# Cross-attention and mixture-of-experts block: row sums by products of their own, the mask of the row scores added by VectorE, normalised rows on ScalarE

**Profile.** How to read it: one execution, slowest core, us unless ns; L and a number is a source line. 1 busy time by engine, 2 the same in 40 slices (tenths; PEclk the granted TensorE clock), 3 DMA queues, 4 the chain that set the end, 5 groups by cost and what they waited for, 6 DMA issues and landing times.

```text
span 301.6 us, 4719 instructions
## 1 busy us (share of the span) xinstructions
PE 217.3 (72%) x1472; PEld 141.9 (47%) x1472; DVE 214.2 (71%) x721; ACT 76.4 (25%) x160; POOL 93.7 (31%) x150
## 2 busy tenths in 40 slices
PE   1999879899899899898986893531121167999950
PEld 0856446465565564664744452330110044686830
DVE  4386487888998998879779949448899892027162
ACT  2113416153333261251531331000000003443200
POOL 2844010523622425216106104230000037224662
PEclk9999979999999999799998577555555555999995
DMA  7433100140420600400303004040002953301410
GB/s 221 118 108 88 26 0 2 37 127 3 139 58 0 195 3 0 141 0 19 122 3 130 9 3 139 0 139 1 0 1 73 380 162 91 99 21 53 121 45 27
DMA packets 19958, 21.92 MB, mean 73 GB/s; under 512 B 3902, under 2 KB 18492, under 8 KB 19932
## 3 DMA queue, kind: packets, MB, share of 16 engines
q1 hardware_dynamic: 17564, 17.15, 17.8%
q0 software_dynamic: 1136, 3.28, 3.6%
q10 hardware_dynamic: 1232, 1.18, 1.2%
HBM read 11.25 MB, written 10.35 MB: 72 GB/s over the span
## 4 chain that ended last, share of the span: by engine, by line
PE 42%; DVE 37%; issue 7%; POOL 6%; DMA 3%; ACT 2%; SPq 1%; DVEq 0%; POOLq 0%
PE bank_a L1227 16%; PE t_ps L1227 13%; PE n_ps L1227 8%; DVE junk L1069 5%; DVE recip_rows L827 4%; PE bank_b L1227 4%; DVE neg_max L794 3%; DVE z L863 3%; DVE k_quads L783 2%; DVE x L841 2%; DVE bn L846 2%; POOL out L534 2%; DMA bias_rows<-in_L_xattn_wv_bias 1%; DVE q_t L771 1%; ACT probs L614 1%
## 5 line engine op out<-in xcount | busy, mean ns | idle before, releaser
L614 ACT ACTIVATE probs<-t_ps 77x512 f32<-77x512 f32 x64 | 33.6, 592 | 44.8 <-PE t_ps L1227 44.8
L436 POOL TENSOR_TENSOR rs<-mv,eps 128x2 f32<-128x2 f32 x16 | 3.7, 229 | 107.3 <-DVE mv L853 64.4
L827 DVE RECIPROCAL recip_rows<-xe 128x256 f32<-128x256 f32 x16 | 27.9, 1744 | 0.0
L794 DVE TENSOR_REDUCE neg_max<-n_ps 128x8 f32<-128x616 f32 x30 | 23.7, 790 | 4.2 <-PE n_ps L1227 4.0
L1227 PE MATMUL n_ps<-k_quads,q_t 64*128 64x308 f32 x120 | 23.7, 471 | 0.5 <-DVE q_t L771 0.5
L1227 PE MATMUL t_ps<-addend_t,add_rows_of 125*77 125x256 bf16 x128 | 20.0, 308 | 1.9 <-ACT probs L614 1.4
L511 POOL DMA_INDIRECT xe<-z_table,source_row x6 | 6.3, 1053 | 47.4 <-DVE target_row L1162 46.2
L1227 PE MATMUL t_ps<-q_t,k_quads 32*77 32x256 f32 x256 | 20.9, 447 | 0.0
L1227 PE MATMUL t_ps<-xe_t,w_sb 128*128 128x320 f32 x64 | 19.7, 469 | 1.0 <-ACT xe_t L702 1.0
L1227 PE MATMUL n_ps<-counts,same_expert 128*128 128x3 bf16 x16 | 3.0, 186 | 22.5 <-DVE junk L1069 22.5
L1188 DVE TENSOR_TENSOR y_b<-n_ps,b_bc 128x256 f32<-128x256 f32 x4 | 1.7, 422 | 23.0 <-PE n_ps L1227 23.0
(11 more groups left out here) (271 smaller groups left out, 469.3 us busy)
## 6 DMA issues: line engine op xcount, KB each, us to landing
w_sb<-in_L_ffn_W SPq DMA_DIRECT2D x4, 1024.0 KB, 9.5
x_in<-in_x SPq DMA_DIRECT2D x8, 256.0 KB, 2.8
z_table<-z SPq DMA_DIRECT2D x8, 256.0 KB, 2.2
state_table<-z SPq DMA_DIRECT2D x8, 256.0 KB, 2.6
state_table<-x_beta SPq DMA_DIRECT2D x8, 256.0 KB, 2.8
out<-base SPq DMA_DIRECT2D x8, 256.0 KB, 3.0
state_table<-state_rows SPq DMA_DIRECT2D x1, 640.0 KB, 3.3
mask_in<-in_mask_BxSxS_ik SPq DMA_DIRECT2D x8, 77.0 KB, 3.1
```

The costliest lines, as they stand in the source:

```text
L614: nc.scalar.activation(probs[0:SK, g, j].rearrange("k s q -> k (s q)"), t_ps[0:SK, j], ACT.Exp).then_inc(e_exp, 1)
L794: V.tensor_reduce(neg_max[:, t, g], n_banks(b, k)[:, :, 0:J * SK].rearrange("p i (m k) -> p i m k", k=SK), AX.X, ALU.max, negate=True).the ...
L827: V.reciprocal(recip_rows[:], pv_sums[:, g, 1]).then_inc(s_recip, 1)
```

**Starting point.**

| | us |
|---|---|
| median of 3 runs | 301.69 |
| lowest and highest run | 300.77, 304.19 |
| the profiled execution's own time | 303.3 |
| its span in the trace | 301.6 |
| TensorE busy | 217.3 (72%) |
| VectorE busy | 214.2 (71%) |
| ScalarE busy | 76.4 (25%) |
| GpSimd busy | 93.7 (31%) |

**Reference program.**

```python
def _layernorm(x):                       # mean 0, variance 1, eps 1e-5
    ...
# attention (16 heads of 16), x: 8 x 256 x 256, ctx: 8 x 77 x 256
q = split_heads(query @ wq + bq)         # query = _layernorm(x)
k = split_heads(ctx @ wk + bk); v = split_heads(ctx @ wv + bv)
scores = einsum('bhqd,bhkd->bhqk', q, k) / sqrt(16)
scores = where(mask == 0, -1e9, scores)
x = x + (softmax(scores) @ v) @ wo + bo
# experts on z = _layernorm(x)
logits = z @ Wr + br                     # top 2 of 8, softmax of the two
# each expert takes its 320 best rows: gelu(xe @ W1 + b1) @ W2 + b2, weighted, added back
out = layernorm(out + z) * gamma + beta
x = x + out
```

**Change tried.** Values and row sums become two sets of products: the values with zeros in the other half of each block, both parities of heads added up in one bank half, and the sums with a padded matrix of ones in the other bank half. Each sum then lies on the lanes of its values, and ScalarE's copy of the bank, the predicated copies and the shuffle are left out. The mask of the natural scores is added by VectorE from PSUM into SBUF ahead of each maximum, in place of two bf16 products on TensorE. On VectorE the third maximum comes ahead of the normalisation of half 0 of the current batch, and the keys, the fourth maximum and the split come behind it; half 1 of the batch before is normalised ahead of the query evacuation. The rows xn of batches 2 to 7 and z of batches 0 to 6 are formed on ScalarE as scale times x plus a shift, where GpSimd computes the shift in two more small operations.

```diff
@@ -115,9 +117,9 @@
         v_pad = sb("v_pad", [SK, 3, H, RB])
         neg_max = sb("neg_max", [P, T, G, 2, J])
         max_rest = sb("max_rest", [P, T, H])
+        masked = sb("masked", [P, 2, 2, J, SK])
         probs = sb("probs", [P, G, J, 2, S])
         recip_rows = sb("recip_rows", [P, S])
-        recip_own = sb("recip_own", [P, S])
         o_t = sb("o_t", [P, G, S])
         x_bo = sb("x_bo", [P, 2, T, D])
...
-        FIRST_CONSTS, SUM_CONSTS, POOL_CONSTS = 7, 12, 19
+        FIRST_CONSTS, SUM_CONSTS, POOL_CONSTS = 8, 13, 20
...
@@ -430,16 +435,25 @@
-            def scale_of(mv, rs, have_mv, added, have_rs, count):
+            negated = [0]
+
+            def scale_of(mv, rs, have_mv, added, have_rs, count, shift, have_shift):
+
 
                 wait(pool, have_mv, count)
                 nc.gpsimd.tensor_tensor(rs[:], mv[:, :, 1], eps[:], ALU.add).then_inc(added, 1)
+                nc.gpsimd.tensor_tensor(neg_mean[:], mv[:, :, 0], minus_one[:], ALU.mult).then_inc(s_neg, 1)
+                negated[0] += 1
                 wait(pool, added, count)
                 nc.gpsimd.tensor_tensor(rs[:], rs[:], minus_half[:], ALU.pow).then_inc(have_rs, 1)
+                pool.wait_ge(s_neg, negated[0])
+                wait(pool, have_rs, count)
+                nc.gpsimd.tensor_tensor(shift[:], neg_mean[:], rs[:], ALU.mult).then_inc(have_shift, 1)
 
             def front_scale(b):
                 wait(pool, s_xn, b)
-                scale_of(mv1, rs1, s_mv1, s_add1, s_rs1, b + 1)
+                wait(pool, s_shift2, b - 3)
+                scale_of(mv1, rs1, s_mv1, s_add1, s_rs1, b + 1, shift1, s_shift1)
 
             def residual_input(b):
                 if b == 0:
@@ -452,7 +466,8 @@
             def back_scale(b):
                 wait(pool, e_z, b)
                 wait(pool, s_rs3, b)
-                scale_of(mv2, rs2, s_mv2, s_add2, s_rs2, b + 1)
+                wait(pool, s_shift1, min(b + 4, B))
+                scale_of(mv2, rs2, s_mv2, s_add2, s_rs2, b + 1, shift2, s_shift2)
 
             def back_beta(b):
@@ -608,16 +623,9 @@
 
                 wait(act, p_pv, G * (b - 1) + g + 1)
                 for j in range(J):
-                    if j == J - 1 and g == 0 and exists(b - 1):
-                        copy_values(b - 1, 1)
                     act.wait_ge(p_t, J * (G * b + g) + j + 1)
                     nc.scalar.activation(probs[0:SK, g, j].rearrange("k s q -> k (s q)"), t_ps[0:SK, j],
                                          ACT.Exp).then_inc(e_exp, 1)
-
-            def copy_values(b, g):
-                act.wait_ge(p_pv, G * b + g + 1)
-                wait(act, e_o, G * (b - 1) + g + 1)
-                nc.scalar.copy(pv_sums[:, g].rearrange("p c s -> p (c s)"), pv_bank(b, g)[:]).then_inc(e_pv, 1)
...
+            def rows_normalised(b):
+                act.wait_ge(s_shift1, b + 1)
+                wait(act, p_xnt, b)
+                for t in range(T):
+                    ins = nc.scalar.activation(xn[:, t], x_in[:, b % 3, t], ACT.Identity, scale=rs1[:, t:t + 1],
+                                               bias=shift1[:, t:t + 1])
+                ins.then_inc(s_xn, 1)
+
+            def z_normalised(b):
+                act.wait_ge(s_shift2, b + 1)
+                wait(act, p_zt, b)
+                wait(act, st_z, 16 * b)
+                wait(act, st_state, 32 * b)
+                wait(act, s_base, b)
+                for t in range(T):
+                    ins = nc.scalar.activation(z[:, t], x2[:, t], ACT.Identity, scale=rs2[:, t:t + 1],
+                                               bias=shift2[:, t:t + 1])
+                ins.then_inc(e_z, 1)
+
             for b in STEPS:
                 if exists(b):
                     exponential(b, 0)
+                    if exists(b + 2) and b + 2 >= ACT_XN:
+                        rows_normalised(b + 2)
                     exponential(b, 1)
                 if exists(b + 2):
                     ctx_and_quarter(b + 2)
+                if exists(b - 1) and b - 1 != B - 1:
+                    z_normalised(b - 1)
                 if b == -2:
                     act.wait_ge(bias_ps, 1)
                     nc.scalar.copy(bias_t[:], n_ps[:, 0, 0:3 * G]).then_inc(bias_ok, 1)
...
-                if exists(b):
-                    copy_values(b, 0)
-                if b == B - 1:
-                    copy_values(b, 1)
...
@@ -724,7 +751,10 @@
                 if then:
                     dve.wait_ge(dve_const, made[0])
 
-            V.memset(v_pad[:], 1.0).then_inc(pads_ok, 1)
+            const(V.memset(v_pad[:], 0.0))
+            const(V.memset(ones_pad[:], 0.0), True)
+            const(V.memset(ones_pad[:, 0, 0:HD], 1.0))
+            V.memset(ones_pad[:, 1, HD:RB], 1.0).then_inc(pads_ok, 1)
             dve.wait_ge(pool_const, FIRST_CONSTS)
             V.tensor_tensor(quad_rows[:], head_rows[:, 0:J], head_rows[:, J:2 * J], ALU.add).then_inc(quads_ok, 1)
 
@@ -740,7 +770,7 @@
                                           accum_out=any_valid[:, t:t + 1])
                 ins.then_inc(s_valid, 1)
                 dve.wait_ge(s_bn1, T * (b + 1))
-                wait(dve, s_rs1, b)
+                wait(dve, s_shift1, b)
                 for t in range(T):
                     ins = V.bn_aggr(mv1[:, t], bn1[:, t])
...
@@ -789,10 +819,15 @@
 
                 g, t = k // T, k % T
                 dve.wait_ge(p_n, 4 * b + k + 1)
+                wait(dve, s_max, 4 * b + k - 1)
                 if k == 0:
                     wait(dve, s_split, b)
-                V.tensor_reduce(neg_max[:, t, g], n_banks(b, k)[:, :, 0:J * SK].rearrange("p i (m k) -> p i m k", k=SK),
-                                AX.X, ALU.max, negate=True).then_inc(s_max, 1)
+                    dve.wait_ge(s_mask, T * (b + 1))
+                V.tensor_tensor(masked[:, k % 2], n_banks(b, k)[:, :, 0:J * SK].rearrange("p i (m k) -> p i m k", k=SK),
+                                addend[:, b % 2, t, 0:SK].unsqueeze(1).unsqueeze(1).to_broadcast([P, 2, J, SK]),
+                                ALU.add).then_inc(s_masked, 1)
+                dve.wait_ge(s_masked, 4 * b + k + 1)
+                V.tensor_reduce(neg_max[:, t, g], masked[:, k % 2], AX.X, ALU.max, negate=True).then_inc(s_max, 1)
...
@@ -806,32 +841,14 @@
                 dve.wait_ge(s_mid, b + 1)
                 V.tensor_tensor(lo, max_rest[:], mid, ALU.subtract).then_inc(s_split, 1)
 
-            def pick(b, g):
-
-
+            def normalise(b, g):
                 bank = pv_bank(b, g)
-                of = G * b + g
-                upper_lanes = upper[:].to_broadcast([P, S])
-                dve.wait_ge(e_pv, of + 1)
-                if of == 0:
-                    dve.wait_ge(pool_const, POOL_CONSTS)
-                    V.tensor_scalar(upper[:], part_i[:, 0:1], HD, None, ALU.bitwise_and).then_inc(upper_ok, 1)
-                    dve.wait_ge(upper_ok, 1)
-                V.copy_predicated(pv_sums[:, g, 1], upper_lanes, bank[:, 0:S]).then_inc(s_pick, 1)
-                V.copy_predicated(pv_sums[:, g, 0], upper_lanes, bank[:, S:2 * S]).then_inc(s_pick, 1)
-
-            def normalise(b, g):
-                of = G * b + g
-                dve.wait_ge(s_pick, 2 * of + 1)
-                wait(dve, s_own, of)
-                V.reciprocal(recip_rows[:], pv_sums[:, g, 1]).then_inc(s_recip, 1)
-                dve.wait_ge(s_recip, of + 1)
-                wait(dve, e_o, of)
-                V.stream_shuffle(recip_own[:], recip_rows[:], mask=[(lane + HD) % RB for lane in range(RB)]).then_inc(s_own, 1)
-                dve.wait_ge(s_own, of + 1)
-                dve.wait_ge(s_pick, 2 * of + 2)
+                dve.wait_ge(p_pv, G * b + g + 1)
+                wait(dve, e_o, G * b + g)
+                V.reciprocal(recip_rows[:], bank[:, S:2 * S]).then_inc(s_recip, 1)
+                dve.wait_ge(s_recip, G * b + g + 1)
                 wait(dve, p_o, b)
-                V.tensor_tensor(o_t[:, g], pv_sums[:, g, 0], recip_own[:], ALU.mult).then_inc(e_o, 1)
+                V.tensor_tensor(o_t[:, g], bank[:, 0:S], recip_rows[:], ALU.mult).then_inc(e_o, 1)
 
             def back_x2(b):
                 dve.wait_ge(p_o, b + 1)
@@ -912,12 +929,10 @@
                 if b == B - 1:
                     routing_constants()
                 if exists(b - 1):
-                    pick(b - 1, 1)
+                    normalise(b - 1, 1)
                 if exists(b + 1):
                     front_q(b + 1)
-                if exists(b - 1):
-                    normalise(b - 1, 1)
-                if exists(b + 2):
+                if exists(b + 2) and b + 2 < ACT_XN:
                     front_xn(b + 2)
                 if exists(b + 1):
                     largest(b + 1, 0)
@@ -928,12 +943,10 @@
                     largest(b + 1, 1)
                 if exists(b - 1):
                     back_mv(b - 1)
-                if exists(b):
-                    pick(b, 0)
                 if exists(b + 1):
```

(46 more changed lines are left out.)

**Effect.** The kernel now needs 11.4% more time.

The changed kernel took 334.11 us (333.19 to 338.01, 3 runs) against 301.69 us: a ratio of 1.1144, 95% interval 1.1078 to 1.121. It is slower by 32.4 us. Forecast were 315 us, 306 to 321: the direction held, the size did not.

What follows compares the result with a forecast made beforehand. The prediction took one loop of waits, half on TensorE and half on VectorE, to set a period of about 21.8 us. Six periods at +2.0 us (12 us) plus 1.5 us at the start took 301.7 to 315.2 us, range 306 to 321.

Steps and rivals of the forecast that it cites:

- VectorE's part of the loop: Loop half from the residual sum x2 through statistics, maxima and keys to the last row maxima: net +1.6 us.
- The mask add: On VectorE, over 616 elements, about 0.83 us each; three of four stand behind the residual sum x2: +2.5 us.
- reciprocal and product: Normalisation of half 0, moved onto the loop ahead of keys and maximum 3: 1.74 and 0.43 us, +2.2 us.
- TensorE's part: Loop half from the last row maxima through transposed scores and weighted values to the output product: net +0.4 us.
- The second set of value products: On TensorE, ahead of the query product: adds 1.07 us.
- The step that failed: Counting the longer chain directly as time: +2.0 us for each of six full periods.
- The start and the first step: First steps, where the maxima also pay for adding the mask: about 1.5 us longer.
- Six steps: Six full periods of the middle loop, each +2.0 us: 12 us.
- The tail: End of the attention: gains on copies and the shuffle what it loses on products, so no net change.
- The way to the other side: Loop closed less tightly, normalisation absorbed, 2 us off VectorE counts in six periods: about 290 us; faster by over 1%: 0.1.

**Why the forecast was right in direction and wrong in size.**

**The main cause.** The change makes VectorE's part of the loop longer, TensorE then stands idle for 2.16 to 2.27 us in five of the seven steps (0.73 to 0.95 before) between its fourth scores and the transposes of z, and behind that stretch its granted clock drops to 0.50 for 6 to 17 us. From 45 to 165 us the mean granted clock was 0.79 in the changed kernel and 0.98 before. Eight unread matmuls a step put in that gap brought the changed kernel from 334.1 to 317.6 us, 16.5 of the 32.4 us that it had lost. The old kernel, with nothing changed but one more reciprocal of 1.74 us a step on VectorE at that place, took 330.5 us, and 309.5 with the same filling matmuls. So half of the loss at least is clock, and the longer gap is enough to cause it without the rest of the change.

This is in line with the Trainium skill, "TensorE: Matmul & The Clock Gate", Part 1 (the HAM clock gate): the slow clock is the default, and the engine's recent activity releases it. The traces of the changed kernel agree: 1.00 until TensorE's 2.27 us wait ended at 92 us, 0.50 behind it, and 1.00 again from 106 us, after TensorE had worked without a break since 94 us.

**VectorE's part of the loop, forecast 1.6 us longer: right, with 1.8 measured.** From the residual add to the end of the split of the maxima it went from 8.5 to 10.3 us. The mask add took 0.79 us where 0.83 was estimated from the residual add; reciprocal and product took 1.75 and 0.42 us as before.

**TensorE's part, forecast 0.4 us longer: right at full clock.** The second set of value products took 1.05 us, where 1.07 was forecast. One step of the changed kernel lasted 27.66 us. In it the router products took 1.82 us against 1.01 at full clock, the transposed mask 1.91 against 1.04, the transposed scores 2.00 against 1.10, the value products 1.94 against 1.07, the row sums 1.93 against 1.05 and the query product 3.07 against 1.99. These differences make 5.4 us. From the end of the split to the residual add that step's TensorE part lasted 17.4 us; less 5.4 it is 12.0, against 11.7 in an undisturbed step before, 0.3 us more. The whole step, 27.66 less 5.4, is 22.25 us. A step of the kernel with the gap filled, taken to full clock in the same way, gives 22.25 too. Both are estimates from the rows. Against an undisturbed step of 20.2 us before, the chain grew by 2.05 us, with 2.0 forecast.

**The step that failed: from a chain 2.0 us longer straight to a time 2.0 us a step longer.** The forecast priced every product of TensorE at its old duration. It had worked out that VectorE would be some 1.6 us later with the keys and maxima on which TensorE waits, and did not ask what TensorE does in that time and afterwards. The four middle steps took 24.87, 27.66, 29.15 and 24.93 us, 26.65 on average: 2.05 us over 20.2 is the chain, 4.4 us are the clock. From the start to the last step of the loop the profiled execution lost 35.7 us, which can be split as an estimate. The start and the first step lost 4.4 us (2.2 and 2.3, at full clock), where 1.5 were forecast; no run gives the reason. Six steps at 2.05 us make 12.3 us, where 12 were forecast. The other 19 us are the clock's, a term that the sum did not have. The trace of before held a hint: the step that was read, 21.8 us long, was not a typical one. Its neighbours took 20.2 us, and in it the clock stood at 0.50 from 124 to 126 us behind an idle stretch of only 0.94 us, with the transposed mask at 1.91 us. So the old schedule already lost the clock now and then.

**The tail, forecast to gain on copies and shuffle what it loses on products: wrong, it gained 7.5 us.** From the start of the last batch's transposed scores to its value products 10.0 us passed where there had been 13.7, and from there to the residual add of the last batch 10.3 where there had been 14.4. In the first stretch the old kernel ran at half clock nearly to its end (the second transposed scores took 2.01 us) and the changed one was back at full by then (1.10); in the second, VectorE no longer has the predicated copies, shuffles and one pass pair over z between its reciprocals. Both reasons are read from the traces and no run isolates them. Last rows of the two timelines of VectorE, before and changed:

```profile
193.12 0.69 DVE L841 TENSOR_TENSOR x<-n_ps,x_bo 128x512 f32<-128x512 f32 x1 [3.00 <-PE n_ps L1227]
```

```profile
221.28 0.69 DVE L858 TENSOR_TENSOR x<-n_ps,x_bo 128x512 f32<-128x512 f32 x1 [2.85 <-PE n_ps L1237]
```

**Which part of the change.** With only the mask back on TensorE the kernel took 310.0 us (303.75 to 312.24): its gap was 1.17 us, some steps kept the full clock and took 21.46 us, another lost it and took 26.33. So the mask adds are worth 22 to 30 us of the 32, though at full clock they cost 0.8 us a step (an estimate): they are what opens the gap wide. With the mask back, TensorE also has the mask products to do, 0.44 us for each tile; what they do for the clock by themselves was not separated from what the shorter gap does. The normalisation moved ahead of the keys was not tried alone.

**The way to the other side**, that the order of work would absorb the moved normalisation and the relief of VectorE would count, did not come about: VectorE's busy time fell by 9.2 us in all, 1.5 us a step in the loop (18.46 to 16.96) where about 2 were forecast, and turned into waits for TensorE.

**What stays open.** How much idle time TensorE can stand here was not found: the clock fell in one step of the old kernel behind 0.94 us, in some steps but not in others behind 1.17 us with the mask back on TensorE, and it did not fall behind 2.29 us in one step of the old kernel with the reciprocal added. So a single gap's length does not predict it, and whatever else does was not isolated.

**What to carry to other kernels.**

Where two engines take turns in a loop, work out how long TensorE is left idle in the new order, not only how much longer the loop is: here 2 us of chain cost 4.8 us a step on average (33.5 over seven), because the wait also slowed all that came behind it. Before matmuls are moved off TensorE to relieve a loop, see how long it will idle without them: with the mask products back, 0.44 us for each tile of scores, the kernel was 22 to 30 us faster. Harmless matmuls in the gap are a quick test of whether a loss is clock or chain.

**What the runs showed of the hardware.**

- The slow stretch can be far longer than the idle stretch ahead of it: 2.16 to 2.27 us of waiting were followed by 6 to 17 us at 0.50, in which fp32 products took 1.8 to 1.9 times as long (1.94 against 1.07 us, 3.78 against 1.99). It need not come: behind one wait of 2.29 us the clock stayed at 1.00.
- Work added on TensorE made a kernel faster: 56 matmuls, 1.73 us for eight, took 16.5 us off.
- The pair of passes over z took 1.97 us on VectorE while GpSimd ran its two wide additions, and 0.74 us for the last batch, when GpSimd was idle; ScalarE took 0.59 us for each such pass beside GpSimd's wide additions, and 0.60 us for the same shape over x with GpSimd idle.
